# A decoder layer on one core: the same attention steps in a new order

### What is the reference?

```python
# x: (4, 512, 256), context: (4, 64, 192), all float32
x = layernorm(x + self_attention(x))     # 16 heads of 16, causal, biases on q, k, v and out
x = layernorm(x + cross_attention(x, c)) # 16 heads of 64, 64 keys, bias on out
x = layernorm(x + experts(x))            # 8 experts, the best 2 of each token, 256 -> 1024 -> 256, exact gelu
```

### What does the change do?

The list holds the same 767 steps; 91 of them stand over ten places from where they were, and no code beside the list changes. At the start, the high halves of the second pair of weights (`wh:1:0`) and of the context's key weights (`wk:0:0`) come behind both copies of the first q and k (`q:0:0`, `q:0:1`), and `wh:1:1` behind `ql:0:1`. The high half of the output weights (`wo:0:0`) stands much sooner, the first folded value products (`VW:0:0`) some places later. The residual tokens of batch 0 are loaded (`xr_in:0:0`) and given their bias (`xb:0:0`) sooner; `va:1:0`, the bias on the values of batch 1, comes later. In the last batch, the last router product `lg:6:0` stands ahead of the last idle step, not behind it, and some `tp` and `idle` steps come later.

```diff
 ORDER = """
-wh:0:0 xT:0:0 xT.l:0:0 xT:0:1 xT.l:0:1 x_in:1:0 wk:0:0 wh:0:1 wh:1:0 q:0:0 q:0:1 ql:0:0 wh:1:1 idle:256:14 ql:0:1
-idle:226:3 st:0:0 wk.l:0:0 st:0:1 m:0:6 cT:0:0 cT.l:0:0 m:0:14 wk:1:0 wk.l:1:0 st:0:2 wk:2:0 m:0:2 v:0:0 m:0:7 st:0:3
...
-m:0:12 store:1:0 stack:1:0 kv.l:0:0 kv:1:0 wo:0:0 va:0:0 m:0:20 kv.l:1:0 v:1:0 m:0:1 wo.l:0:0 va:1:0 A:0:0 m:0:5 kv:2:0
-m:0:13 kv:3:0 kv.l:2:0 m:0:21 x_in:2:0 kv.l:3:0 A.l:0:0 A.s:0:0 A:1:0 mT:0:0 m:1:0 A.l:1:0 max:0:0 VW:0:0 xT:2:0
-VW.l:0:0 s:0:0 VW.s:0:0 xT.l:2:0 m:1:1 s:0:1 s:0:2 m:1:2 wg:0:0 A.s:1:0 s:0:3 xT:2:1 xT.l:2:1 VW:1:0 VW.l:1:0 A:2:0
...
-A:4:0 ct.n:0:0 ct:0:0 ql:2:1 m:1:12 A.l:4:0 xr_in:0:0 VW:4:0 m:1:13 VW.l:4:0 s:0:9 m:1:14 w:0:4 s:0:10 s:0:11 m:1:15
...
-pv:0:3 s:1:0 xb:0:0 ct:0:3 s:1:1 A.s:7:0 ct.n:0:3 cx:0:0 cx:0:1 v:2:0 cx.l:0:0 cx.l:0:1 o:0:0 o.d:0:0 r:0:0 o:0:1 s:1:2
...
-rt.l:6:0 O:3:3 tp:4:0 idle:251:10 O.d:3:3 tp:5:0 r:3:3 lg.l:6:0 n:3:3 lg:6:0
+wh:0:0 xT:0:0 xT.l:0:0 xT:0:1 xT.l:0:1 wh:0:1 q:0:0 x_in:1:0 q:0:1 idle:256:14 ql:0:0 idle:226:3 wh:1:0 ql:0:1 wk:0:0
+st:0:0 st:0:1 wh:1:1 m:0:6 st:0:2 m:0:14 wk.l:0:0 v:0:0 wo:0:0 m:0:2 cT:0:0 m:0:7 m:0:15 st:0:3 cT.l:0:0 m:0:8 xT:1:0
...
+kv.l:2:0 kv:3:0 store:1:0 m:0:21 A.l:0:0 kv.l:3:0 stack:1:0 A.s:0:0 mT:0:0 A:1:0 max:0:0 A.l:1:0 m:1:0 VW:0:0 VW.l:0:0
+xT:2:0 A.s:1:0 s:0:0 xT.l:2:0 xT:2:1 s:0:1 xT.l:2:1 s:0:2 m:1:1 s:0:3 A:2:0 VW.s:0:0 m:1:2 VW:1:0 A.l:2:0 w:0:0 s:0:4
+VW.l:1:0 m:1:3 w:0:1 s:0:5 s:0:6 m:1:4 s:0:7 xr_in:0:0 w:0:2 m:1:5 VW.s:1:0 A.s:2:0 s:0:8 pv:0:0 VW:2:0 VW.l:2:0 q:2:0
...
+m:1:10 A:4:0 m:1:11 A.l:4:0 VW:4:0 va:1:0 A.s:4:0 m:1:12 s:0:10 VW.l:4:0 w:0:5 VW.s:4:0 m:1:13 pv:0:1 s:0:11 s:0:12
...
+s:0:15 s:0:16 m:1:17 A:6:0 m:1:18 A.l:6:0 m:1:19 VW:6:0 m:1:20 wg:0:0 s:0:17 ct:0:1 VW.l:6:0 w:0:8 xb:0:0 ct.n:0:1
...
+ct.n:0:3 s:0:19 w:0:10 w:0:11 pv:0:3 max:1:0 s:1:0 ct:0:3 A.s:7:0 s:1:1 cx:0:0 cx.l:0:0 cx:0:1 VW.s:7:0 v:2:0 xT:3:0
...
+n:3:2 T:3:7 idle:228:3 T.l:3:6 T.l:3:7 rt:6:0 rt.l:6:0 O:3:3 tp:5:0 lg:6:0 idle:251:10 O.d:3:3 lg.l:6:0 r:3:3 n:3:3
 """
```

More of the change, by code:

```diff
@@ L113 @@
 ORDER = """
-wh:0:0 xT:0:0 xT.l:0:0 xT:0:1 xT.l:0:1 x_in:1:0 wk:0:0 wh:0:1 wh:1:0 q:0:0 q:0:1 ql:0:0 wh:1:1 idle:256:14 ql:0:1
-idle:226:3 st:0:0 wk.l:0:0 st:0:1 m:0:6 cT:0:0 cT.l:0:0 m:0:14 wk:1:0 wk.l:1:0 st:0:2 wk:2:0 m:0:2 v:0:0 m:0:7 st:0:3
-m:0:15 st:0:4 m:0:8 idle:224:3 m:0:16 cT:1:0 cT.l:1:0 xT:1:0 st:0:5 xT.l:1:0 m:0:0 xT:1:1 xT.l:1:1 st:0:6 m:0:3 st:0:7
-wk.l:2:0 m:0:9 q:1:0 ql:1:0 m:0:17 W:0:0 m:0:10 m:0:18 q:1:1 W.l:0:0 ql:1:1 m:0:4 W:1:0 m:0:11 W.l:1:0 m:0:19 kv:0:0
-m:0:12 store:1:0 stack:1:0 kv.l:0:0 kv:1:0 wo:0:0 va:0:0 m:0:20 kv.l:1:0 v:1:0 m:0:1 wo.l:0:0 va:1:0 A:0:0 m:0:5 kv:2:0
@@ L119 @@
-m:0:13 kv:3:0 kv.l:2:0 m:0:21 x_in:2:0 kv.l:3:0 A.l:0:0 A.s:0:0 A:1:0 mT:0:0 m:1:0 A.l:1:0 max:0:0 VW:0:0 xT:2:0
-VW.l:0:0 s:0:0 VW.s:0:0 xT.l:2:0 m:1:1 s:0:1 s:0:2 m:1:2 wg:0:0 A.s:1:0 s:0:3 xT:2:1 xT.l:2:1 VW:1:0 VW.l:1:0 A:2:0
-m:1:3 VW.s:1:0 w:0:0 s:0:4 w:0:1 s:0:5 s:0:6 m:1:4 w:0:2 s:0:7 m:1:5 pv:0:0 A.l:2:0 VW:2:0 m:1:6 VW.l:2:0 q:2:0 m:1:7
-A.s:2:0 A:3:0 m:1:8 w:0:3 ql:2:0 m:1:9 VW.s:2:0 s:0:8 m:1:10 A.l:3:0 A.s:3:0 VW:3:0 VW.l:3:0 q:2:1 m:1:11 VW.s:3:0
-A:4:0 ct.n:0:0 ct:0:0 ql:2:1 m:1:12 A.l:4:0 xr_in:0:0 VW:4:0 m:1:13 VW.l:4:0 s:0:9 m:1:14 w:0:4 s:0:10 s:0:11 m:1:15
@@ L124 @@
-A.s:4:0 VW.s:4:0 w:0:5 s:0:12 pv:0:1 m:1:16 s:0:13 A:5:0 m:1:17 A.l:5:0 VW:5:0 w:0:6 VW.l:5:0 A.s:5:0 m:1:18 s:0:14
-w:0:7 VW.s:5:0 s:0:15 s:0:16 store:2:0 m:1:19 A:6:0 VW:6:0 A.l:6:0 m:1:20 VW.l:6:0 w:0:8 pv:0:2 s:0:17 A.s:6:0 ct.n:0:1
-m:1:21 ct:0:1 s:0:18 A:7:0 ct.n:0:2 VW.s:6:0 mT:1:0 A.l:7:0 w:0:9 ct:0:2 s:0:19 VW:7:0 max:1:0 w:0:10 VW.l:7:0 w:0:11
-pv:0:3 s:1:0 xb:0:0 ct:0:3 s:1:1 A.s:7:0 ct.n:0:3 cx:0:0 cx:0:1 v:2:0 cx.l:0:0 cx.l:0:1 o:0:0 o.d:0:0 r:0:0 o:0:1 s:1:2
-VW.s:7:0 o.d:0:1 stack:2:0 idle:225:3 x_in:3:0 m:2:0 n:0:0 s:1:3 w:1:0 m:2:1 r:0:1 s:1:4 s:1:5 va:2:0 n:0:1 m:2:2
@@ L129 @@
[L129 to L158, removed]
@@ L159 @@
-T.l:3:4 O:3:1 xe:3:3 T.l:3:5 xs:3:3 xp:3:3 O:3:2 O.d:3:1 O.d:3:2 r:3:2 n:3:2 T:3:6 T:3:7 T.l:3:6 rt:6:0 T.l:3:7
-rt.l:6:0 O:3:3 tp:4:0 idle:251:10 O.d:3:3 tp:5:0 r:3:3 lg.l:6:0 n:3:3 lg:6:0
+wh:0:0 xT:0:0 xT.l:0:0 xT:0:1 xT.l:0:1 wh:0:1 q:0:0 x_in:1:0 q:0:1 idle:256:14 ql:0:0 idle:226:3 wh:1:0 ql:0:1 wk:0:0
+st:0:0 st:0:1 wh:1:1 m:0:6 st:0:2 m:0:14 wk.l:0:0 v:0:0 wo:0:0 m:0:2 cT:0:0 m:0:7 m:0:15 st:0:3 cT.l:0:0 m:0:8 xT:1:0
+st:0:4 xT.l:1:0 m:0:16 st:0:5 m:0:0 cT:1:0 cT.l:1:0 xT:1:1 xT.l:1:1 idle:224:3 m:0:3 wk:1:0 st:0:6 m:0:9 st:0:7
@@ new lines @@
+wk.l:1:0 wk:2:0 m:0:17 wk.l:2:0 va:0:0 q:1:0 ql:1:0 m:0:10 m:0:18 W:0:0 m:0:4 q:1:1 W.l:0:0 m:0:11 wo.l:0:0 W:1:0
+m:0:19 kv:0:0 W.l:1:0 m:0:12 kv.l:0:0 kv:1:0 m:0:20 kv.l:1:0 v:1:0 m:0:1 ql:1:1 A:0:0 m:0:5 kv:2:0 m:0:13 x_in:2:0
+kv.l:2:0 kv:3:0 store:1:0 m:0:21 A.l:0:0 kv.l:3:0 stack:1:0 A.s:0:0 mT:0:0 A:1:0 max:0:0 A.l:1:0 m:1:0 VW:0:0 VW.l:0:0
+xT:2:0 A.s:1:0 s:0:0 xT.l:2:0 xT:2:1 s:0:1 xT.l:2:1 s:0:2 m:1:1 s:0:3 A:2:0 VW.s:0:0 m:1:2 VW:1:0 A.l:2:0 w:0:0 s:0:4
+VW.l:1:0 m:1:3 w:0:1 s:0:5 s:0:6 m:1:4 s:0:7 xr_in:0:0 w:0:2 m:1:5 VW.s:1:0 A.s:2:0 s:0:8 pv:0:0 VW:2:0 VW.l:2:0 q:2:0
@@ new lines @@
+m:1:6 A:3:0 ql:2:0 m:1:7 w:0:3 VW.s:2:0 m:1:8 VW:3:0 q:2:1 A.l:3:0 VW.l:3:0 w:0:4 ql:2:1 m:1:9 s:0:9 A.s:3:0 VW.s:3:0
+m:1:10 A:4:0 m:1:11 A.l:4:0 VW:4:0 va:1:0 A.s:4:0 m:1:12 s:0:10 VW.l:4:0 w:0:5 VW.s:4:0 m:1:13 pv:0:1 s:0:11 s:0:12
+ct:0:0 m:1:14 store:2:0 s:0:13 A:5:0 ct.n:0:0 m:1:15 VW:5:0 VW.l:5:0 A.l:5:0 w:0:6 A.s:5:0 s:0:14 w:0:7 m:1:16 VW.s:5:0
+s:0:15 s:0:16 m:1:17 A:6:0 m:1:18 A.l:6:0 m:1:19 VW:6:0 m:1:20 wg:0:0 s:0:17 ct:0:1 VW.l:6:0 w:0:8 xb:0:0 ct.n:0:1
+A.s:6:0 VW.s:6:0 wg.l:0:0 pv:0:2 x_in:3:0 m:1:21 s:0:18 A:7:0 ct.n:0:2 w:0:9 mT:1:0 VW:7:0 A.l:7:0 VW.l:7:0 ct:0:2
@@ new lines @@
+ct.n:0:3 s:0:19 w:0:10 w:0:11 pv:0:3 max:1:0 s:1:0 ct:0:3 A.s:7:0 s:1:1 cx:0:0 cx.l:0:0 cx:0:1 VW.s:7:0 v:2:0 xT:3:0
+cx.l:0:1 xT.l:3:0 s:1:2 o:0:0 o.d:0:0 o:0:1 w:1:0 stack:2:0 r:0:0 ax:0:0 s:1:3 o.d:0:1 m:2:0 n:0:0 r:0:1 s:1:4 s:1:5
+m:2:1 n:0:1 w:1:1 m:2:2 w:1:2 xa:0:0 s:1:6 pv:1:0 xa.l:0:0 m:2:3 xa:0:1 xa.l:0:1 s:1:7 s:1:8 m:2:4 w:1:3 m:2:5 S:0:0
+S:0:1 S.d:0:0 s:1:9 S.d:0:1 xe:0:0 m:2:6 xs:0:0 w:1:4 xp:0:0 s:1:10 m:2:7 vw:0:0 idle:225:3 S:0:2 S.d:0:2 w:1:5 va:2:0
+x1b:0:0 xT:3:1 S:0:3 xT.l:3:1 pv:1:1 T:0:0 s:1:11 S.d:0:3 S:0:4 T:0:1 T.l:0:0 S.d:0:4 xe:0:1 S:0:5 T.l:0:1 s:1:12
@@ new lines @@
+S.d:0:5 xe:0:2 s:1:13 S.c:0:6 xs:0:1 O.d:0:0 O:0:0 m:2:8 xp:0:1 w:1:6 S.c:0:7 m:2:9 S:0:6 xs:0:2 m:2:10 S.m:0:3
+xr_in:1:0 ct.n:1:0 s:1:14 S:0:7 ct:1:0 T:0:2 T:0:3 q:3:0 T.l:0:2 xp:0:2 T.l:0:3 m:2:11 w:1:7 m:2:12 S.p:0:3 xe:0:3
+s:1:15 w:1:8 m:2:13 pv:1:2 O:0:1 xs:0:3 xp:0:3 ql:3:0 O.d:0:1 s:1:16 T:0:4 r:0:2 T.l:0:4 m:2:14 ax:1:0 q:3:1 ql:3:1
+ct.n:1:1 ct:1:1 m:2:15 m:2:16 w:1:9 m:2:17 T:0:5 T.l:0:5 store:3:0 s:1:17 s:1:18 m:2:18 s:1:19 xb:1:0 m:2:19 T:0:6
+T:0:7 T.l:0:6 w:1:10 T.l:0:7 m:2:20 w:1:11 ct.n:1:2 pv:1:3 ct:1:2 m:2:21 O:0:2 stack:3:0 O.d:0:2 mT:2:0 ct:1:3 n:0:2
@@ new lines @@
+cx:1:0 ct.n:1:3 cx.l:1:0 O:0:3 max:2:0 cx:1:1 O.d:0:3 cx.l:1:1 r:0:3 s:2:0 m:3:0 n:0:3 s:2:1 o.d:1:0 s:2:2 r:1:0 o:1:0
+o:1:1 s:2:3 o.d:1:1 r:1:1 m:3:1 v:3:0 n:1:0 n:1:1 m:3:2 w:2:0 xr_in:2:0 xa:1:0 xa.l:1:0 xa:1:1 w:2:1 x1b:1:0 xa.l:1:1
+s:2:4 s:2:5 m:3:3 S:1:0 S:1:1 S.d:1:0 S.d:1:1 S.d:1:2 S:1:2 S.d:1:3 vw:1:0 s:2:6 s:2:7 S:1:3 xb:2:0 w:2:2 m:3:4 pv:2:0
+xe:1:0 s:2:8 xs:1:0 xp:1:0 w:2:3 xe:1:1 m:3:5 S:1:4 S.d:1:4 S.d:1:5 s:2:9 s:2:10 S:1:5 T:1:0 T.l:1:0 T:1:1 w:2:4
+T.l:1:1 s:2:11 w:2:5 xs:1:1 m:3:6 O.d:1:0 xp:1:1 xe:1:2 pv:2:1 O:1:0 m:3:7 s:2:12 va:3:0 rt:0:0 T:1:2 T:1:3 w:2:6
@@ new lines @@
+rt.l:0:0 T.l:1:2 T.l:1:3 m:3:8 S.c:1:6 xs:1:2 S:1:6 s:2:13 m:3:9 S:1:7 S.c:1:7 m:3:10 s:2:14 ct:2:0 ct.n:2:0 xp:1:2
+m:3:11 w:2:7 m:3:12 O:1:1 S.m:1:3 w:2:8 O.d:1:1 m:3:13 s:2:15 ct.n:2:1 s:2:16 S.p:1:3 ct:2:1 m:3:14 T:1:4 pv:2:2
+T.l:1:4 xe:1:3 m:3:15 w:2:9 m:3:16 T:1:5 T.l:1:5 s:2:17 s:2:18 r:1:2 m:3:17 O:1:2 xs:1:3 O.d:1:2 xp:1:3 m:3:18 s:2:19
+ct:2:2 ct.n:2:2 m:3:19 w:2:10 m:3:20 T:1:6 w:2:11 T.l:1:6 m:3:21 pv:2:3 T:1:7 ct:2:3 mT:3:0 T.l:1:7 cx:2:0 ct.n:2:3
+cx.l:2:0 n:1:2 cx:2:1 cx.l:2:1 O:1:3 max:3:0 lg:0:0 O.d:1:3 ax:2:0 lg.l:0:0 rt.l:1:0 s:3:0 r:1:3 o.d:2:0 s:3:1 rt:1:0
@@ new lines @@
+o.d:2:1 o:2:0 s:3:2 s:3:3 n:1:3 o:2:1 r:2:0 w:3:0 r:2:1 s:3:4 idle:243:7 vw:2:0 n:2:0 s:3:5 w:3:1 n:2:1 tp:0:0 s:3:6
+lg:1:0 lg.l:1:0 w:3:2 pv:3:0 xa:2:0 xa:2:1 rt:2:0 xa.l:2:0 s:3:7 w:3:3 xa.l:2:1 s:3:8 rt.l:2:0 ct:3:0 x1b:2:0 S:2:0
+ct.n:3:0 S.d:2:0 s:3:9 S.d:2:1 S:2:1 s:3:10 S:2:2 S.d:2:2 xe:2:0 w:3:4 xs:2:0 s:3:11 S.d:2:3 S:2:3 xr_in:3:0 s:3:12
+S:2:4 S.d:2:4 xp:2:0 xe:2:1 S.d:2:5 w:3:5 xs:2:1 S:2:5 s:3:13 pv:3:1 S.c:2:6 S:2:6 T:2:0 xp:2:1 T:2:1 xe:2:2 w:3:6
+T.l:2:0 s:3:14 S.c:2:7 T.l:2:1 w:3:7 xs:2:2 lg:2:0 S:2:7 rt:3:0 xp:2:2 s:3:15 lg.l:2:0 ax:3:0 T:2:2 S.m:2:3 S.p:2:3
@@ new lines @@
+rt.l:3:0 O:2:0 T:2:3 T.l:2:2 xe:2:3 O.d:2:0 ct:3:1 s:3:16 T.l:2:3 xs:2:3 ct.n:3:1 T:2:4 T.l:2:4 xp:2:3 O.d:2:1 w:3:8
+s:3:17 O:2:1 pv:3:2 T:2:5 s:3:18 T.l:2:5 r:2:2 w:3:9 tp:1:0 T:2:6 T.l:2:6 xb:3:0 T:2:7 s:3:19 T.l:2:7 O:2:2 O:2:3 n:2:2
```

(7 more changed lines are left out.)

### What did one profiled run look like?

One profiled execution on the slowest core, in us unless ns is written; L12 is line 12 of the kernel. 1 busy time (PEld: TensorE's weight loads), 2 busy tenths in 40 slices (PEclk: granted clock), 3 DMA queues, 4 the chain that ended last, 5 costly groups with the idle time before them and its releaser, 6 DMA issues. The chain is left out here.

```text
span 665.3 us, 13627 instructions
## 1 busy us (share of the span) xinstructions
PE 614.1 (92%) x5253; PEld 419.0 (63%) x5253; DVE 526.5 (79%) x957; ACT 405.3 (61%) x617; POOL 310.2 (47%) x359
## 2 busy tenths in 40 slices
PE   6999898879999999899989887999999999999994
PEld 2445444444554645464664645699988999998973
DVE  4586866528878888887868878799999999999725
ACT  4564687754565555356731434488798897977604
POOL 9203546546374343545632641345275662772224
PEclk9799999999999999999999987799999999999998
DMA  8304435575015300010210037678877988776255
GB/s 263 125 0 149 171 124 165 187 226 219 1 64 194 121 6 32 34 66 1 96 65 1 1 129 261 219 241 271 276 265 261 305 285 282 253 281 219 88 202 209
DMA packets 67248, 105.74 MB, mean 159 GB/s; under 512 B 4688, under 2 KB 47400, under 8 KB 66160
## 3 DMA queue, kind: packets, MB, share of 16 engines
q1 hardware_dynamic: 63440, 94.65, 42.0%
q0 software_dynamic: 3744, 10.23, 4.6%
HBM read 81.86 MB, written 22.94 MB: 158 GB/s over the span
## 5 line engine op out<-in xcount | busy, mean ns | idle before, releaser
L252 DVE TENSOR_REDUCE rowmax<-M 128x1 f32<-128x512 f32 (+3 forms) x176 | 104.2, 633 | 29.4 <-PE M L242 27.3
L225 PE MATMUL HB<-xT,w 128*128 128x256 f16 (+1 forms) x1104 | 107.9, 258 | 0.3 <-DVE xT L1706 0.3
L1872 PE MATMUL YB<-w,h 128*128 128x256 f16 x936 | 105.9, 273 | 0.1
L225 PEld LDWEIGHTS HB<-xT,w 128*128 128x128 f16 x1104 | 95.1, 99 | 10.9 <-DVE xT L1706 1.4
L706 ACT ACTIVATE probs<-R 128x1024 f32<-128x1024 f32 x80 | 79.3, 1024 | 35.1 <-PE R L1088 34.9
L1872 PEld LDWEIGHTS YB<-w,h 128*128 128x128 f16 x936 | 91.5, 98 | 10.7 <-issue 0.4
L1526 ACT ACTIVATE hf<-HB,b 128x256 f32<-128x256 f32 (+1 forms) x184 | 69.9, 445 | 39.1 <-PE HB L225 37.9
L566 POOL TENSOR_SCALAR_AFFINE_SELECT probs<-probs 128x256 f32<-128x256 f32 x128 | 50.1, 411 | 80.1 <-ACT probs L706 78.7
L1433 POOL DMA_INDIRECT xg<-scratch_xs,src x39 | 68.9, 1768 | 35.7 <-DVE src L1694 13.1
L1441 POOL DMA_INDIRECT scratch_ys<-y,dst x39 | 43.1, 1104 | 90.3 <-ACT y L1506 85.1
L1718 DVE SCALAR_TENSOR_TENSOR w<-w2f,w 128x2048 f16<-128x2048 f32 x23 | 52.6, 2287 | 8.5 <-ACT w L1512 8.5
(11 more groups left out here) (293 smaller groups left out, 1061.0 us busy)
## 6 DMA issues: line engine op xcount, KB each, us to landing
w1f<-in_W SPq DMA_DIRECT2D x23, 1024.0 KB, 7.4
w2f<-in_W SPq DMA_DIRECT2D x23, 1024.0 KB, 7.1
scratch_ax<-stage SPq DMA_DIRECT2D x16, 256.0 KB, 2.5
scratch_vw<-stage SPq DMA_DIRECT2D x16, 256.0 KB, 3.1
a_x<-scratch_ax SPq DMA_DIRECT2D x4, 1024.0 KB, 4.8
vw<-scratch_vw SPq DMA_DIRECT2D x4, 1024.0 KB, 5.0
parts<-scratch_ys SPq DMA_DIRECT2D x8, 512.0 KB, 7.6
scratch_qk<-qk SPq DMA_DIRECT2D x6, 512.0 KB, 4.3
```

Of the source, the lines that this page charges most:

```text
L225: last = nc.tensor.matmul(out, left(a, k), right(b, k), start=(k == 0 and m == 0), stop=(k == n - 1 and m == 2))
L252: return nc.vector.tensor_reduce(rowmax[:, t, par * PAIRS + p0:par * PAIRS + p0 + pairs], bank[:, 0:pairs * wide].rearrange("p (n w) -> p ...
L1872: last = M.matmul(YB[q][:, t, :], h[:, q, a, m, t * 128:t * 128 + 128], w2[:, q, b, m, :], start=((m, a, b) == (0, 0, 0)), stop=((m, a) == ...
```

### How fast was the old version?

| what | value |
| --- | --- |
| median time | 667.34 us |
| the profiled execution, its span | 667.05 us, 665.3 us |
| TensorE / VectorE / ScalarE / GpSimd busy | 614.1 / 526.5 / 405.3 / 310.2 us |
| TensorE busy in 0 to 20, 20 to 40, 40 to 60 us | 14.04, 19.10, 18.63 us |
| TensorE busy in 120 to 140, 140 to 160 us | 16.46, 16.33 us |
| TensorE busy in 360 to 380, 380 to 400 us | 18.57, 16.49 us |
| granted TensorE clock of 2.4 GHz, 0 to 20, 20 to 40, 400 to 420 us | 0.94, 0.89, 0.67 |
| TensorE's longest waits: on the reduction of score maxima; on the copy of q | 7.5 us in 16 waits; 3.2 us in one |

### What was expected?

The attention block was taken as bound by TensorE, busy some 347 of the first 380 us. Gains of 3.2 us (start) and 0.5 us (bias) sum to 3.7 us, so 663.6 us; predicted 663.5 us, range 657 to 668 us.

### Did it help?

New time over old: 0.990, so faster.

The new order ran at 0.990 of the time before, with a 95% interval of 0.9873 to 0.9928: from 667.3 us to about 660.6 us, some 6.7 us faster (4.8 to 8.5 us by the interval), which is under 2%.

What follows compares the result with a forecast made beforehand.

Steps and rivals of the forecast that it cites:

- the folded values and the tail: The later fold and the kernel's tail: put at zero, within 3 us either way.
- The wait at the start: Start: q copied at once, not after two high halves; idle products begin at 13.86 us, not 17.04 us.
- The size of that gain: Start: the first stacking products begin about 3.2 us sooner; 3.2 us counted in the sum.
- Most of it reaches the end: From the start on: TensorE is nearly full, so most of the 3.2 us should reach the end.
- The bias on the residual tokens: GpSimd, 2.36 us ahead of a batch 1 mask: done sooner, mask free some 1.5 us earlier; 0.5 us counted.
- The copy of the output weights: ScalarE, 1.92 us: relieved around 80 us, burdened around 32 us where stacking copies wait behind it; net zero.
- The later moves: After the start: only the later fold and the tail were named, at zero, within 3 us either way.
- The tail at zero: End of the kernel: no gain or loss, within 3 us either way together with the later fold.
- The way to the other side: Early output-weight copy holds stacking 1.9 us; later folded values push first output product some 5 us; ends at about 670.5 us.

### Why was the prediction right, and where it was not?

The time, about 660.6 us (ratio 0.990), lies in the forecast range of 657 to 668 us and within 2% of the time before, but the gain was 6.7 us where the forecast's sum had 3.7 us. The main cause of the measured outcome is twofold, and the two parts are about equal. ScalarE copies the first q as soon as TensorE has finished it, which ends a wait of 3.2 us at the start and is worth 2.7 us at the end of the attention block; and the new order of the steps from batch 0's output product on lets TensorE stand less in the last three batches, 13.4 us in place of 15.8 us, and with the work that it draws into the wait at that product is worth 2.8 us. The second part had no term in the forecast. The range held because it left 3 us either way for the folded values and the tail, and the gain beyond the sum came from neither; in that part the time came out inside the range by luck.

- **The wait at the start, right.** The forecast was that two weight conversions of ScalarE, which waited for a load, held the copy of q, and that without them the idle products begin at 13.86 us. They began at 13.83 us in place of 17.04 us. With these three steps moved alone the kernel took 0.9952 of the time before (0.9918 to 0.9986), and the attention block ended at 386.25 us in place of 390.68 us.
- **The size of that gain, 3.2 us forecast.** The trace shows 4.8 us at the first stacking product and 4.4 us at the end of attention, of which some 1.7 us are one less stretch of low clock in that execution. Without what the clock took, 2.7 us are left, so 0.5 us of the wait's length was lost on the way. Filling the wait did not do the same: with 13 more idle products put into it the next products ran at full clock, 3.83 us for 17 in place of 5.53 us, but the granted clock then fell to 0.57 at 23 to 28 us, and the attention block ended only 0.3 us sooner.
- **Most of it reaches the end, right.** With the three steps moved alone the lead was 4.3 us at the first output product of batch 0 and 4.4 us at the end of attention. Between the two TensorE stood for 15.7 us, against 15.8 us before, so no later wait swallowed it.
- **The bias on the residual tokens, 0.5 us forecast, not shown.** It came 15 us sooner, and the mask behind it followed the mask ahead by 1.55 us in place of 2.68 us, but TensorE had no listed wait on that mask. All other moves in batch 0 together brought about 1 us, near the limit of what these traces can tell.
- **The copy of the output weights, net zero forecast, not shown.** It was forecast to leave the time around 80 us and to come around 32 us; it stood at 63.06 us, and in the new order it begins at 27.25 us and takes 1.90 us. The last stacking copy came 1.4 us later than with the three start steps moved alone (39.86 against 38.46 us), which fits the burden that was feared, but other steps moved there too. No run moved this copy by itself.
- **The later moves, at nothing in the forecast: the step that failed.** The forecast put the folded values and the tail at zero and had no term for the steps between, in batches 1 to 3. From the first output product of batch 0 to the end of attention the kernel took 240.76 us before, 240.65 us with the three start steps moved alone and 240.00 us with the new order up to that product only; with the new order behind it, it took 237.85 us, 237.86 us with the old start and 237.91 us with batch 0 otherwise as before. The granted clock was 1.00 in this stretch in all six. TensorE stood for 15.7 to 15.8 us in the first three and for 13.2 to 13.4 us in the others; about 0.5 us of the difference between before and the new order in length is work that now runs ahead of the product. The time saved lies between the output products of batches 1 and 2 (4.63 to 3.58 us) and of batches 2 and 3 (2.52 to 1.38 us). The listed waits on normalised tokens fell from 3.1 to 0.7 us over the stretch, but not all of this was gained: in the last batch's part TensorE stood for 5.1 us before and after, as waits of 0.7 and 0.8 us on the shifted scores and the transposed tokens took their place. Which single moves bring it was not settled.
- **The tail at zero, right.** From the last batch's first output product to the router it took 42.1 us before and 42.2 us after, the moved router product and idle steps included.
- **The way to the other side did not come.** The later folded values were to push the fold's last store and with it the first output product. That store was issued at 135.89 us in place of 141.35 us, and the wait of 1.8 us for the context at that product is gone; four transposes and four score products run in its place.

The Trainium skill ("TensorE: Matmul & The Clock Gate", section "What's actually happening") says that a gate lets TensorE's clock through at half or in full, by how busy it has lately been. The trace agrees on the two levels: before, TensorE had stood for 3.17 us, the granted clock then read 0.50 from 18 to 21 us, which is 1.2 GHz, and the 17 products of 512 columns took 5.53 us; at 1.00, which is 2.4 GHz, they took 3.84 us. With 13 products more in that wait the clock stayed at 1.00 there and fell some 6 us later, between 23 and 24 us and not between 17 and 18 us, where TensorE was busy for 0.60 and 0.54 of the two us from 22 to 24 us.

### What carries over to other kernels?

On an engine that serves the fullest one, put the step that frees the fullest engine ahead of conversions that wait for a load: three moved steps were worth about 3 us here. When a whole order changes, read the table of waits in every stage and not only at the largest gap: several waits of about 1 us and less, on layer norms, contexts and maxima, were worth about as much together as the one of 3.2 us. Compare the time in which the fullest engine stands, not only the length of a stretch, since a new order also moves work across its ends. And before an end in one trace is compared with an end in another, add up what the granted clock took in each: two executions of the same list differed by 3.2 us at the same product.

### What did the runs show of the hardware?

The granted clock falls at other places in other executions, and not after every gap. With the three start steps moved alone TensorE was busy for 0.60, 0.71 and 0.82 of the three us from 19 to 22 us, and the clock then read 0.50 from 23 to 26 us; a kernel with the same list up to there was busy for 0.59, 0.65 and 0.89, and its clock stayed at 1.00. The attention block lost between 1.7 and 6.8 us to the clock in six traces; of these two, one lost 3.4 us before 150 us and the other nothing. No move tried here controlled that.

A small VectorE copy of 128x32 elements, which spreads the stamp, took as long as the fill that GpSimd ran beside it. Timeline of the new order:

```profile
4.43 3.63 POOL L530 MEMSET qs<- 128x4096 f16 x1
4.50 3.62 DVE L769 CAST stamp<-squares 128x32 f16<-128x32 f32 x1
```

The copy ended at 8.12 us, 0.06 us behind the fill at 8.06 us. The Trainium skill ("SBUF — State Buffer", section "Who interferes with whom") has an exclusive lock on a port pair that VectorE and GpSimd share. The trace fits it, with 3.62 us for a copy of 32 elements in each partition, where VectorE's operations on 1024 elements take 1.2 us in this kernel; no run moved the fill away from the copy.
